# A feed-forward stage with its tokens in quarters, and a second layer with stationary weights

### What does this kernel compute?

```python
h = layernorm(xt, g_ffn, b_ffn)
h = jax.nn.gelu(h @ W1 + b1, approximate=False) @ W2 + b2    # 512 -> 2048 -> 512
xt = xt + h
return layernorm(xt, g_norm_out, b_norm_out)
```

### Which lines change?

The 800 tokens go through both layers in four quarters of 200 (two blocks each). The first layer of a quarter moves 200 columns instead of 400. The second layer now has parts of W2 as stationary weights and 200 tokens of `HT` moving; its result has the width on partitions, so ScalarE copies it to `YT` and TensorE turns it back block by block into `pb`, from which VectorE goes on as before. The turns of the input blocks 2 to 7 and of the normed blocks 0 to 3 stand between the first layer's groups of matmuls; the results of a quarter are turned back after the first layer of the next one. The last quarter's results, and the normed blocks 4 to 7, come after the last matmul. The semaphores of the two gathering stages are now one set shared by both.

```diff
@@ -956,27 +956,46 @@
 def stage_mlp(nc, I, G, slot):
 
 
+
+    NQ, QB = 4, B // 4
+    QT = QB * T
+    quarters = range(NQ)
     with ExitStack() as ctx:
         c = Core(nc, ctx, "mlp")
         st, mv, rs = c.sb("st", [T, B, 6]), c.sb("mv", [T, B, 2]), c.sb("rs", [T, 2, B])
         rows = c.sb("rows", [T, 5, D])
         b1 = c.sb("b1", [128, KF])
         W1, W2 = slot.W1, slot.W2
-        HT = c.sb("HT", [128, KF, NTOK])
+        HT, YT = c.sb("HT", [128, KF, QT]), c.sb("YT", [128, KD, QT])
         pt = c.ps("pt", [128, 2, 512])
-        ph = c.ps("ph", [128, 4, 512])
+        ph = c.ps("ph", [128, 2, 512])
         py = c.ps("py", [128, 2, 512])
+        pb = c.ps("pb", [128, 2, 512])
         s_w1, s_w2, s_k = c.sem("w1_in"), c.sem("w2_in"), c.sem("consts_in")
-        NH = 2 * KF
+
+
+        def turns_in(q, f):
+            if f is None:
+                return [("in", b) for b in range(QB)] if q == 0 else []
+            out = []
+            if f in (7, 15) and q + 1 < NQ:
+                out.append(("in", QB * (q + 1) + (f == 15)))
+            if f in (3, 11) and q >= 2:
+                out.append(("normed", QB * (q - 2) + (f == 11)))
+            return out
+
+        late = [("normed", b) for b in range(QB * (NQ - 2), B)]
+        order = turns_in(0, None) + [t for q in quarters for f in range(KF) for t in turns_in(q, f)] + late
+        at = {t: n for n, t in enumerate(order)}
+        turned = lambda t: f"{t[0]}{t[1]}"
...
-            sp.wait_ge(*P(f"h{NH - 1}"))
+            sp.wait_ge(*PH(f"h{NQ - 1}_{KF - 1}"))
...
-                dve.wait_ge(*PY(f"y{b}"))
+                dve.wait_ge(*PB(f"b{b}"))
                 dve.wait_ge(*GP(f"b{b}"))
-                step(dve.tensor_tensor(y, py[0:T, b % 2, :], y, ALU.add), f"y{b}")
+                step(dve.tensor_tensor(y, pb[0:T, b % 2, :], y, ALU.add), f"y{b}")
...
         @block.scalar
         def _(act):
-            turn_scalar(act, P, A, pt, G.XT)
-            for i in range(NH):
-                act.wait_ge(*P(f"h{i}"))
-                act.activation(HT[:, i // 2, (i % 2) * 400:(i % 2 + 1) * 400], ph[:, i % 4, 0:400], ACT.Gelu,
-                               bias=b1[:, i // 2:i // 2 + 1]).then_inc(*A.done(f"h{i}"))
-            for b in range(B):
+            def copy_turn(t):
+                act.wait_ge(*PT(turned(t)))
+                b = t[1]
+                act.activation(G.XT[:, :, b * T:(b + 1) * T], pt[:, at[t] % 2, 0:KD * T].rearrange("p (k t) -> p k t", k=KD),
+                               ACT.Copy).then_inc(*AT.done(turned(t)))
+
+            def root(pre, b):
+                act.wait_ge(*V(f"{pre}mean{b}"))
+                act.activation(rs[:, 0, b:b + 1], mv[:, b, 1:2], ACT.Sqrt, bias=G.eps[0:T, 0:1]).then_inc(*AN.done(f"{pre}std{b}"))
+
+            def copy_second(q, m):
+                act.wait_ge(*PY(f"y{q}_{m}"))
+                if q:
+                    act.wait_ge(*PB(f"b{QB * q - 1}"))
+                act.activation(YT[:, m, :], py[:, m % 2, 0:QT], ACT.Copy).then_inc(*AY.done(f"y{q}_{m}"))
+
+            for t in turns_in(0, None):
+                copy_turn(t)
+            for q in quarters:
+                for f in range(KF):
+                    act.wait_ge(*PH(f"h{q}_{f}"))
+                    act.activation(HT[:, f, :], ph[:, f % 2, 0:QT], ACT.Gelu, bias=b1[:, f:f + 1]).then_inc(*AH.done(f"h{q}_{f}"))
+                    for t in turns_in(q, f):
+                        copy_turn(t)
+                roots = [(pre, b) for b in range(QB * (q - 1), QB * q) for pre in "on"] if q else []
+                for m in range(KD):
+                    if roots:
+                        root(*roots[m])
+                    copy_second(q, m)
+            for b in range(QB * (NQ - 1) - QB, QB * (NQ - 1)):
+                copy_turn(("normed", b))
+            for b in range(QB * (NQ - 1), B):
                 for pre in "on":
-                    act.wait_ge(*V(f"{pre}mean{b}"))
-                    act.activation(rs[:, 0, b:b + 1], mv[:, b, 1:2], ACT.Sqrt, bias=G.eps[0:T, 0:1]).then_inc(*AN.done(f"{pre}std{b}"))
-                if b:
-                    turn_copy(act, PT, AT, pt, G.XT, b - 1)
-            turn_copy(act, PT, AT, pt, G.XT, B - 1)
+                    root(pre, b)
+            for b in range(QB * (NQ - 1), B):
+                copy_turn(("normed", b))
 
         @block.tensor
         def _(pe):
-            turn_tensor(pe, P, A, lambda b: V(f"fshifted{b}"), G.N, pt, G.ident)
-            pe.wait_ge(*A(f"turned{B - 1}"))
+            def turn(t):
+                kind, b = t
+                if at[t] >= 2:
+                    pe.wait_ge(*AT(turned(order[at[t] - 2])))
+                pe.wait_ge(*V(f"fshifted{b}" if kind == "in" else f"ncentred{b}"))
+                for k in range(KD):
+                    ins = pe.transpose(pt[:, at[t] % 2, k * T:(k + 1) * T], G.N[:, b, k * 128:(k + 1) * 128], G.ident[0:T, 0:T])
+                ins.then_inc(*PT.done(turned(t)))
+
+            def turn_back(q):
+                pe.wait_ge(*AY(f"y{q}_{KD - 1}"))
+                for u in range(QB):
+                    b = QB * q + u
+                    if b >= 2:
+                        pe.wait_ge(*V(f"y{b - 2}"))
+                    for m in range(KD):
+                        ins = pe.transpose(pb[0:T, b % 2, m * 128:(m + 1) * 128], YT[:, m, u * T:(u + 1) * T], G.ident[:])
+                    ins.then_inc(*PB.done(f"b{b}"))
+
+            for t in turns_in(0, None):
+                turn(t)
             pe.wait_ge(s_w1, 16)
-            for i in range(NH):
-                f, half = divmod(i, 2)
-                if i >= 4:
-                    pe.wait_ge(*A(f"h{i - 4}"))
-                for k in range(KD):
-                    ins = pe.matmul(ph[:, i % 4, 0:400], W1[:, k, f * 128:(f + 1) * 128],
-                                    G.XT[:, k, half * 400:(half + 1) * 400], start=k == 0, stop=k == KD - 1)
-                ins.then_inc(*P.done(f"h{i}"))
-            pe.wait_ge(*A(f"h{NH - 1}"))
-            pe.wait_ge(s_w2, 16)
-
-            def turn_normed(b):
-                pe.wait_ge(*V(f"ncentred{b}"))
-                if b >= 2:
-                    pe.wait_ge(*AT(f"turned{b - 2}"))
-                turn_one(pe, PT, G.N, pt, G.ident, b)
-
-            for b in range(B):
-                if b >= 2:
-                    pe.wait_ge(*V(f"y{b - 2}"))
+            for q in quarters:
+                pe.wait_ge(*AT(turned(("in", QB * q + QB - 1))))
                 for f in range(KF):
-                    ins = pe.matmul(py[0:T, b % 2, :], HT[:, f, b * T:(b + 1) * T], W2[:, f, :],
-                                    start=f == 0, stop=f == KF - 1)
-                ins.then_inc(*PY.done(f"y{b}"))
-                if b:
-                    turn_normed(b - 1)
-            turn_normed(B - 1)
+                    if f >= 2:
+                        pe.wait_ge(*AH(f"h{q}_{f - 2}"))
+                    elif q:
+                        pe.wait_ge(*AH(f"h{q - 1}_{f + KF - 2}"))
+                    for k in range(KD):
+                        ins = pe.matmul(ph[:, f % 2, 0:QT], W1[:, k, f * 128:(f + 1) * 128], G.XT[:, k, q * QT:(q + 1) * QT],
+                                        start=k == 0, stop=k == KD - 1)
+                    ins.then_inc(*PH.done(f"h{q}_{f}"))
+                    for t in turns_in(q, f):
+                        turn(t)
+                if q:
+                    turn_back(q - 1)
+                else:
+                    pe.wait_ge(s_w2, 16)
+                pe.wait_ge(*AH(f"h{q}_{KF - 1}"))
+                for m in range(KD):
+                    if m >= 2:
+                        pe.wait_ge(*AY(f"y{q}_{m - 2}"))
+                    elif q:
+                        pe.wait_ge(*AY(f"y{q - 1}_{m + KD - 2}"))
+                    for f in range(KF):
+                        ins = pe.matmul(py[:, m % 2, 0:QT], W2[:, f, m * 128:(m + 1) * 128], HT[:, f, :],
+                                        start=f == 0, stop=f == KF - 1)
+                    ins.then_inc(*PY.done(f"y{q}_{m}"))
+            turn(late[0])
+            turn(late[1])
+            turn_back(NQ - 1)
+            for t in late[2:]:
+                turn(t)
...
-        s_g = [c.sem(f"gathered{b}") for b in range(B)]
+        s_g = G.gathered
...
-                dve.wait_ge(s_g[b], 32)
+                dve.wait_ge(s_g[b], 16 + 32)
...
+        G.gathered = [c.sem(f"gathered{b}") for b in range(B)]
```

More of the change, by code:

```diff
@@ L973, in stage_mlp @@
                                                            "nstats", "nmean", "nrstd", "ncentred")])
-        A = Steps(c.sem("scalar"), turn_names() + [f"h{i}" for i in range(NH)])
+        PT, AT = (Steps(c.sem(n), [turned(t) for t in order]) for n in ("turned", "columns"))
+        PH, AH = (Steps(c.sem(n), [f"h{q}_{f}" for q in quarters for f in range(KF)]) for n in ("inner", "activated"))
```

(2 more changed lines are left out.)

### Where does the old version spend its time?

One profiled execution on the slowest core, in us unless ns is written; L12 is line 12 of the kernel. 1 busy time (PEld: TensorE's weight loads), 2 busy tenths in 40 slices (PEclk: granted clock), 3 DMA queues, 4 the chain that ended last, 5 costly groups with the idle time before them and its releaser, 6 DMA issues. The chain is left out here.

```text
span 2125.7 us, 22511 instructions
## 1 busy us (share of the span) xinstructions
PE 1691.5 (80%) x7620; PEld 1179.6 (55%) x7621; DVE 734.4 (35%) x1583; ACT 491.7 (23%) x1077; POOL 242.5 (11%) x277
## 2 busy tenths in 40 slices
PE   0786778777959998499994999899729787979692
PEld 0683556662325543367772444455427677978682
DVE  7915999928550044100002554234320000000003
ACT  1233444410002200022220333345301111112210
POOL 0002443402010000100001000122030000000003
PEclk9756888768979999599996999779859899989896
DMA  6003132110040200499954000100244424455403
GB/s 212 4 10 119 62 103 92 42 48 0 0 156 22 79 0 0 159 361 312 302 196 145 25 15 7 28 0 0 85 159 172 169 98 153 158 192 191 176 34 109
DMA packets 87685, 223.13 MB, mean 105 GB/s; under 512 B 11267, under 2 KB 24980, under 8 KB 77813
## 3 DMA queue, kind: packets, MB, share of 16 engines
q1 hardware_dynamic: 80366, 202.69, 27.5%
q0 software_dynamic: 7168, 18.45, 2.8%
HBM read 197.35 MB, written 23.76 MB: 104 GB/s over the span
## 5 line engine op out<-in xcount | busy, mean ns | idle before, releaser
L1699 PE MATMUL pair_ph<-g_XT,slot_W 128*128 128x240 f32 (+6 forms) x1024 | 197.3, 358 | 70.9 <-issue 70.8
L1699 PEld LDWEIGHTS pair_ph<-g_XT,slot_W 128*128 128x128 f32 x1024 | 183.7, 202 | 84.1 <-issue 73.5
L1708 PE MATMUL pair_py<-g_NY,slot_W 128*128 128x240 f32 (+6 forms) x1024 | 182.1, 340 | 4.3 <-ACT g_NY L1654 3.2
L1708 PEld LDWEIGHTS pair_py<-g_NY,slot_W 128*128 128x128 f32 x1024 | 171.5, 190 | 14.9 <-ACT g_NY L1654 5.2
L1618 DVE TENSOR_SCALAR g_NY<-pair_py,pair_b2e 128x240 f32<-128x240 f32 (+6 forms) x32 | 13.9, 435 | 433.7 <-PE pair_py L1708 433.7
L1452 PEld LDWEIGHTS ffn_ph<-g_XT,slot_W 128*128 128x128 f32 x1024 | 118.0, 195 | 4.2 <-issue 4.2
L1452 PE MATMUL ffn_ph<-g_XT,slot_W 128*128 128x125 f32 x1024 | 118.2, 278 | 0.4 <-ACT g_XT L1406 0.4
L1471 PE MATMUL ffn_py<-slot_W,g_XT 128*125 128x512 f32 x256 | 111.7, 594 | 0.6 <-issue 0.5
L1075 PE MATMUL mlp_py<-slot_W,mlp_HT 128*100 128x512 f32 x256 | 111.1, 592 | 0.7 <-ACT mlp_HT L1039 0.7
L1654 ACT ACTIVATE g_NY<-pair_ph,pair_b1e 128x240 f32<-128x240 f32 (+6 forms) x128 | 55.5, 434 | 174.3 <-PE pair_ph L1699 174.3
L1383 DVE TENSOR_TENSOR ffn_Y<-ffn_py,ffn_b2r 125x512 f32<-125x512 f32 x8 | 5.5, 692 | 249.4 <-PE ffn_py L1471 163.1
(11 more groups left out here) (352 smaller groups left out, 2591.3 us busy)
## 6 DMA issues: line engine op xcount, KB each, us to landing
slot_W<-in_e_w_dram SPq DMA_DIRECT2D x32, 4096.0 KB, 23.6
topk_CT<-in_ctxT_dram SPq DMA_DIRECT2D x8, 1083.0 KB, 9.5
slot_W<-in_W_dram SPq DMA_DIRECT2D x2, 4096.0 KB, 22.5
topk_CR<-in_ctx_dram SPq DMA_DIRECT2D x8, 960.0 KB
rows<-kern_zeros SPq DMA_DIRECT2D x6, 1024.0 KB
pair_XE<-rows SPq DMA_DIRECT2D x8, 768.0 KB, 4.5
results<-pair_Y POOLq DMA_DIRECT2D x8, 768.0 KB, 4.1
topk_Wf<-in_Wf_dram SPq DMA_DIRECT2D x8, 512.0 KB, 3.5
```

The costliest lines, as they stand in the source:

```text
L1699: ins = pe.matmul(ph[:, f % 4, 0:w], W1[:, k, f * 128:(f + 1) * 128], XET[:, k, 0:w], start=k == 0, stop=k == KD - 1)
L1708: ins = pe.matmul(py[:, m % 2, 0:w], W2[:, f, m * 128:(m + 1) * 128], HT[:, f, 0:w], start=f == 0, stop=f == KF - 1)
```

### How fast was the old version?

| | |
|---|---|
| median of 3 runs | 2127.6 us (2125.37 to 2131.02) |
| profiled execution | 2127.48 us, span 2125.7 us |
| PE busy | 1691.5 us, 80% of the span |
| DVE, ACT, POOL busy | 734.4, 491.7, 242.5 us |
| first layer, L1059 | 89.1 us PE busy, 256 instructions of 400 columns |
| second layer, L1075 | 111.1 us PE busy, 256 instructions of 512 columns |

### What was expected?

TensorE was taken to set the pace where the change acts, except at the stage's ends. Terms of -17 (matmul stream), -10 (start) and +8 us (end) summed to -19, giving 2109 us, between 2100 and 2119; faster 0.92.

### What happened to the run time?

New time over old: 0.9899, so faster.

The changed kernel takes 2107.45 us (median of 5 runs, 2101.72 to 2113.42) against 2127.73 for the kernel before (5 runs): a ratio of 0.9899, 95% interval 0.9873 to 0.9925, 20.3 us less. The execution in the profile took 2109.2 us with a span of 2107.5. Two executions far slower than the rest, 6856.07 us of the kernel before and 4384.58 us of the kernel with quarters and the old second layer, are left out of the ratios of the later runs.

The account below looks back on a forecast made before the run.

Parts of the forecast that it names:

- -17 us for TensorE: Both layers of the feed-forward stage: 185 us on TensorE where they took 202, about 17 us saved.
- -10 for the start: Stage start: two turned blocks suffice, so the first matmul waits for W1, at 632 us instead of 642, 10 us saved.
- +8 for the end: Stage end: two blocks instead of one left to VectorE, some 6.7 us a block, plus 1.3 copying and turning: 8 back.
- Both layers at the pace of 200 columns, 176 us, and 3 for the low clock: Both layers: 1024 instructions at some 0.172 us, from the pair stage's 0.177 for 208 columns; 3 us low clock at start.
- 5 us of turns in the stream and 1.5 of waits: TensorE's stream: 5 us of turns now inside it and 1.5 us of waits between layers, within the 185 us.
- The rest of the program unchanged: Behind the stage: the prediction says only that the router there is unchanged, and its sum gives it no term.
- The way to slower: Both layers: shorter matmuls with twice the weight loads pause, 0.32 us each, 328 us for 1024, kernel about 2261; slower 0.04.

### Why was the prediction right?

**What made the kernel faster.** The feed-forward stage went from 240.2 to 218.8 us, 21.4 less, and the kernel from 2127.73 to 2107.45 us. The main part is the second layer, which moves 200 tokens against stationary weights where it moved 512 columns of W2 against 100 tokens: its TensorE time fell from 111.1 to 87.4 us. With the old form put back into the new order of work, the stage took 232.2 us, 13.4 more (14.1 when both were measured again). The other part is the earlier start: with all eight blocks turned first the stage took 225.1 us, 6.3 more. The two make 19.7 of the 21.4 us; the other 1.7 were not measured apart. The early start is seen in the stage only; the kernel's ratio to before was 0.9902 without it and 0.9899 with it, each uncertain by about 0.0025.

The prediction added up three terms, -17 us for TensorE, -10 for the start and +8 for the end, and gave 2109 us. Measured in the stage they were -18.7, -10.6 and +7.9.

- *Both layers at the pace of 200 columns, 176 us, and 3 for the low clock.* Measured, by busy time: 91.7 + 87.4 = 179.1 us. The pace was read from another stage, where 208 columns with stationary weights took 0.177 us each. In proportion that is 0.1705 us for 200 columns and 174.6 us for both layers; the prediction wrote 0.172 and 176, and at 1024 times the second layer's 0.171 it is 174.8. The low clock cost 3.1 us: the first 64 matmuls, of which those up to 640 us ran at a granted clock of 0.50 (1.2 GHz) and those behind 643 at 1.00 (2.4 GHz), took 13.96 us from the first start to what follows them, and the same 64 of the next quarter 10.83. TensorE had waited 4.6 us for W1 just before. The pace carried over because it goes by columns here: 512 columns took 0.434 us (111.1 / 256), 400 columns 0.339 (86.8 / 256, with the second layer alone changed, in halves) and 200 columns 0.171 (87.4 / 512), all about 0.85 ns a column. Twice as many weight loads cost nothing that can be seen. A load engine that is busy 157.46 of 158.20 us is no sign here that the loads are the limit: in an expert stage of the same kernel, 1024 matmuls of 125 columns, each with its load of 128 columns, took 118.7 us, 0.116 us each, so such loads can follow each other faster than the 0.171 us of 200 columns. (At 125 columns the pace is 0.93 ns a column; whether the loads count there was not tested.) The Trainium skill, "TensorE: Matmul & The Clock Gate", section "Step-by-step: what each phase is for", says that the next weights can be loaded while a matmul runs. The trace agrees: between 659.4 and 817.6 matmuls fill 157.94 and loads 157.46 of 158.20 us.
- *5 us of turns in the stream and 1.5 of waits.* The turns were about right and the waits too much: TensorE waited 0.3 us. From the start of a turned block to what follows it 0.34 us pass, and 0.88 for the turning back of a quarter, as here:

```profile
704.07 0.51 PE L1100 MATMUL mlp_pt<-g_ident,g_NY 100*128 100x100 f32 x4
...
704.41 1.04 PE L1110 MATMUL mlp_pb<-g_ident,mlp_YT 128*100 128x128 f32 x8
...
705.29 3.89 PE L1140 MATMUL mlp_py<-mlp_HT,slot_W 128*128 128x200 f32 x22
```

Ten turned blocks and three quarters stand in the stream, 6.1 us. The stretch of matmuls was 183.2 us where the prediction had 185, so the saving was 18.7 us (201.9 to 183.2) and not 17. It adds up by starts: 10.83 us for 64 matmuls of the first layer and 21.72 for 128 of the second make 173.5 for both, and with 3.1 of low clock, 6.1 of turns and 0.3 of waits 183.0. So the layers themselves were 2.5 us shorter than the 176, and that is most of what the prediction missed here. (Busy times add up to more, since the modelled end of each run of matmuls overlaps the next run: 0.51 us for the turned block above, but 0.34 to the next start.)
- *The start waits for W1 and no longer for eight blocks: 10 us.* Measured 10.6 (29.7 to 19.1 us into the stage). W1 landed 16.8 us after its issue. With all eight blocks turned first, and the rest of the change kept, the first matmul came 28.4 us into the stage, 9.3 later, but the stretch of matmuls was 3.0 shorter (180.2 us), so that 6.3 of the gain stay. About 2.1 of the 3.0 are the six turns that move into the stream, which the prediction had booked there; the first layer itself also took longer with the early start (91.7 against 89.9 us), at the granted clock of 0.50 for longer.
- *Two blocks left to VectorE instead of one: 8 us back.* Measured 7.9 (8.6 to 16.5), with 6.7 us from block to block, as VectorE's last block took in the kernel before (844.17 to 850.82 in its timeline), and 1.3 for copying and turning back.
- *The rest of the program unchanged.* Between the two profiles it grew by 3.2 us, 2.9 of them ahead of the stage, where two executions of one program (quarters with the old second layer) differ by 8.2. Behind the stage it stayed within 1.6 us. This was assumed and not argued, and it does not hold for every variant: with quarters and the old second layer the stage was 8.0 us shorter than before (6.6 when measured again), and the kernel as long as before (ratios 0.9996 and 1.0000), with 9.1 and 9.9 us more behind the stage. So it was partly luck that this held, and that the forecast came within 1.6 us of the measured time: the stage fell by 2.4 us more than the terms add up to, and the rest of the program grew by 3.2.
- *The way to slower, pauses of the kind seen in the pair stage's first layer,* did not come: the whole stream has 0.3 us of waiting between 634.4 and 817.6. In the pair stage those pauses stand at the start of an expert, ahead of its first matmul or a few matmuls behind it, and do not come with every matmul, as that sum had it: in the kernel before they are 70.8 us in nine pauses for 1024 matmuls.

**What the order is for.** The quarters do not make the matmuls cheaper. With the second layer alone changed, in two halves behind the whole first layer, TensorE's stretch was 25.1 us shorter than before, but the stage only 3.2, since VectorE had four blocks left at the end, which took 31.1 us instead of 8.6. In quarters six blocks are normed beneath the matmuls and two are left, 16.5 us.

### What carries over to other kernels?

Count the moved columns: where TensorE streamed without pause here, its time went by them, about 0.85 ns each from 200 to 512 columns in float32, and the operand that is short on one side (100 tokens of 128) was better moved than held: 87.4 us against 111.1. What the stationary form costs is the turning back and the loss of results block by block, so cut the tokens into parts whose vector work fits beneath the next part's matmuls, and price the last part's work, which nothing covers. Compare the stage in the trace as well as the kernel's time: here the program behind the stage took between 1266.6 and 1283.0 us from variant to variant.

### What did the runs show of the hardware that was not expected?

With the feed-forward stage written in another way, the later stages took another time, although their instructions are the same (but for the semaphores of the two gathering stages, one set in the changed kernel and in all the variants, two in the kernel before). From the next stage's first load to the end took 1273.1 us before, 1273.4 and 1274.7 in the changed kernel, 1274.2 with all blocks turned first, 1282.2 and 1283.0 with quarters and the old second layer, and 1266.6 with the second layer alone changed. Where a program was profiled twice, its two times are 1.3 us apart or less. The pauses that TensorE makes in the pair stage without waiting for anything in the profile go roughly the same way. This is the line of the waits view for the kernel before, the two executions of the changed kernel, the one with all blocks turned first, the two with the old second layer, and the one with the second layer alone (total, times, longest):

```profile
PE pair_ph L1699 <- issue: 70.8, 9, 16.4
```
```profile
PE pair_ph L1766 <- issue: 74.3, 8, 16.6
```
```profile
PE pair_ph L1766 <- issue: 73.5, 8, 16.3
```
```profile
PE pair_ph L1764 <- issue: 73.8, 8, 16.4
```
```profile
PE pair_ph L1741 <- issue: 76.3, 11, 16.1
```
```profile
PE pair_ph L1741 <- issue: 78.4, 10, 16.1
```
```profile
PE pair_ph L1730 <- issue: 70.3, 8, 16.2
```

In the code they stand where TensorE's stream branches, by a register, to the matmuls for an expert's number of columns; no load is under way in the last 4.3 us of the pause that ends at 1676.34 us in the kernel before (DMA share 0.02). They are at most part of the difference: between the kernel before and the one with the second layer alone they differ by 0.5 us and the time behind the stage by 6.5. What sets their length is open.
